# Two buffers in turn for the weighted keys of a head

**Trace summary.** One profiled execution on the slowest core, in us unless ns is written; L12 is line 12 of the kernel. 1 busy time (PEld: TensorE's weight loads), 2 busy tenths in 40 slices (PEclk: granted clock), 3 DMA queues, 4 the chain that ended last, 5 costly groups with the idle time before them and its releaser, 6 DMA issues.

```text
span 263.8 us, 5533 instructions
## 1 busy us (share of the span) xinstructions
PE 238.0 (90%) x1775; PEld 184.7 (70%) x1775; DVE 207.3 (79%) x509; ACT 168.2 (64%) x307; POOL 142.8 (54%) x166
## 2 busy tenths in 40 slices
PE   8996787989889998998999879789998999999994
PEld 8454566767667777767877657577776876779982
DVE  2559999797878979888997998888979676676553
ACT  2733888787877687787778466877778660214321
POOL 1029988877778787687878446778782100000000
PEclk9999999999999999999999999999999999999998
DMA  7950035437262544736354316263444703400002
GB/s 217 370 209 0 0 123 121 172 83 220 81 164 119 119 159 79 212 118 149 123 119 161 80 73 167 102 140 122 119 159 112 209 4 109 211 0 2 0 2 80
DMA packets 13766, 31.73 MB, mean 120 GB/s; under 512 B 1458, under 2 KB 10674, under 8 KB 13490
## 3 DMA queue, kind: packets, MB, share of 16 engines
q1 hardware_dynamic: 13314, 30.82, 38.8%
q10 hardware_dynamic: 432, 0.65, 0.7%
HBM read 19.14 MB, written 12.32 MB: 119 GB/s over the span
## 4 chain that ended last, share of the span: by engine, by line
PE 54%; DVE 18%; issue 13%; ACT 10%; POOL 3%; DVEq 1%; ACTq 0%; POOLq 0%
DVE Pb L554 8%; PE tp L974 6%; PE sc L829 6%; PE pvbank L850 6%; PE pvbank L848 5%; PE sc L831 4%; PE sc L830 4%; ACT Kh L354 4%; PE sc L1060 3%; PE tp L1070 3%; ACT Pb L359 3%; POOL Kl L256 2%; DVE w2s L689 2%; ACT PT L406 2%; DVE kc L498 2%
## 5 line engine op out<-in xcount | busy, mean ns | idle before, releaser
L359 ACT ACTIVATE Pb<-Pb,nbias 128x512 f32<-128x512 f32 x128 | 90.5, 719 | 43.8 <-DVE Pb L554 43.1
L554 DVE TENSOR_SCALAR_CACHE_REDUCE Pb<-sc,col 128x512 f32<-128x512 f32 x128 | 91.3, 737 | 9.3 <-PE sc L831 9.1
L829 PE MATMUL sc<-Kh,Ql 128*128 128x512 f32 x124 | 57.1, 460 | 9.1 <-POOL Kl L256 5.0
L974 PE MATMUL tp<-cst,Pb 128*128 128x128 f32 x332 | 50.2, 274 | 6.7 <-ACT PT L406 6.5
L974 PEld LDWEIGHTS tp<-cst,Pb 128*128 128x128 f32 x332 | 40.0, 140 | 21.2 <-issue 7.1
L256 POOL TENSOR_TENSOR Kl<-kc,Kh 128x512 fp32r<-128x512 f32 x29 | 37.3, 1287 | 32.2 <-ACT Kh L354 32.0
L831 PE MATMUL sc<-Kh,Qh 128*128 128x512 f32 x124 | 48.9, 394 | 0.0
L830 PE MATMUL sc<-Kl,Qh 128*128 128x512 f32 x124 | 48.8, 393 | 0.0
L406 ACT ACTIVATE PT<-tp 128x512 f32<-128x512 f32 x79 | 45.9, 581 | 1.2 <-PE tp L974 1.2
L268 POOL TENSOR_TENSOR td<-ta,tc_ 128x512 f32<-128x512 f32 x31 | 41.2, 1330 | 2.6
L498 DVE SCALAR_TENSOR_TENSOR kc<-Kp,col,td 128x512 f32<-128x512 f32 x31 | 31.2, 1005 | 12.0 <-POOL Kl L256 11.7
(11 more groups left out here) (241 smaller groups left out, 303.3 us busy)
## 6 DMA issues: line engine op xcount, KB each, us to landing
swap<-w2s SPq DMA_DIRECT2D x15, 768.0 KB, 3.3
PT<-swap SPq DMA_DIRECT2D x60, 192.0 KB, 3.8
w1s<-in_w SPq DMA_DIRECT2D x1, 2048.0 KB, 10.1
w2s<-in_w SPq DMA_DIRECT2D x1, 2048.0 KB, 7.8
cst<-in_consts SPq DMA_DIRECT2D x1, 648.0 KB, 5.5
xTs<-in_xT SPq DMA_DIRECT2D x2, 256.0 KB, 3.4
we<-in_wexp SPq DMA_DIRECT2D x2, 256.0 KB, 3.9
b2s<-in_b2row SPq DMA_DIRECT2D x1, 512.0 KB, 10.9
```

The costliest lines, as they stand in the source:

```text
L359: act.activation(Pb[:, k, :], Pb[:, k, :], ACT.Exp, bias=nbias[:, k:k + 1], scale=-1.0)\
L554: dve.tensor_scalar(Pb[:, k, :], SC[k % 4][:, :], cb, None, ALU.subtract, ALU.min, accum_out=nbias[:, k:k + 1]).then_inc(s["mx"], 1)
L829: pe.matmul(SC[k][:, :], ql, Kh[:, h2, :], start=True, stop=False)
L974: mm = pe.transpose(bank[:, k * 128:(k + 1) * 128], Pb[:, u % RING, k * 128:(k + 1) * 128], ident)
```

**Starting point.**

- time, median of 3: 266.44 us
- profiled execution, its own time: 265.81 us
- its span in the trace: 263.8 us
- TensorE (PE) busy: 238.0 us, 90%
- VectorE (DVE) busy: 207.3 us, 79%
- ScalarE (ACT) busy: 168.2 us, 64%
- GpSimd (POOL) busy: 142.8 us, 54%
- granted TensorE clock: 0.997 of full

**Computes.**

```python
scores = jnp.einsum('bhqd,bhkd->bhqk', Q, K) / np.sqrt(dh)
x = scores.transpose(0, 2, 1, 3).reshape(b * s, h, s)
x = lax.conv_general_dilated(x, conv_w, window_strides=(1,), padding=[(1, 1)],
                             dimension_numbers=('NCW', 'OIW', 'NCW'))
x = x + conv_b[None, :, None]
weights = jax.nn.softmax(x.reshape(b, s, h, s).transpose(0, 2, 1, 3), axis=-1)
out = jnp.einsum('bhqk,bhkd->bqhd', weights, V).reshape(b, s, e)
return out @ Wo.T + bo
```

**Modification.** kc gets a second buffer; every reader and writer takes the buffer of the head's parity. The middle tap of a head, which waited until the low half of the head before had been made, now waits for that of two heads before.

```diff
-        kc = sb("kc", [128, S])
+        kc = sb("kc", [128, 2, S])
...
             def low_half(hd, n):
...
-                pool.tensor_tensor(Kl[:, n, :], kc[:, :], Kh[:, n, :].bitcast(f32), ALU.subtract)\
+                pool.tensor_tensor(Kl[:, n, :], kc[:, n, :], Kh[:, n, :].bitcast(f32), ALU.subtract)\
...
             def high_half(hd, n):
                 act.wait_ge(s["kc"], hd + 1)
                 act.wait_ge(s["sc"], QT * (hd - 1))
-                act.activation(Kh[:, n, :], kc[:, :], ACT.Copy).then_inc(s["hi"], 1)
+                act.activation(Kh[:, n, :], kc[:, n, :], ACT.Copy).then_inc(s["hi"], 1)
...
                 dve.wait_ge(s["d"], hd)
-                if isinstance(hd, int) and hd == 1:
+                if not isinstance(hd, int) or hd > 2:
+                    dve.wait_ge(s["lo"], hd - 2)
+                elif hd == 2:
                     dve.wait_ge(s["kl0"], 1)
-                else:
-                    dve.wait_ge(s["lo"], hd - 1)
-                dve.scalar_tensor_tensor(kc[:, :], Kp[:, b, 1:S + 1], w, td[:, n, :], ALU.mult, ALU.add)\
+                dve.scalar_tensor_tensor(kc[:, n, :], Kp[:, b, 1:S + 1], w, td[:, n, :], ALU.mult, ALU.add)\
                     .then_inc(s["kc"], 1)
```

More of the change, by code:

```diff
@@ L290, in group @@
                             pool.wait_ge(s["hi"], hd + 3)
-                            pool.tensor_tensor(Kl[:, j % 2, :], kc[:, :], Kh[:, j % 2, :].bitcast(f32),
+                            pool.tensor_tensor(Kl[:, j % 2, :], kc[:, j % 2, :], Kh[:, j % 2, :].bitcast(f32),
                                                ALU.subtract).then_inc(s["lo"], 1)
@@ L340, in high_first @@
                 act.wait_ge(s["kc"], hd + 1)
-                act.activation(Kh[:, hd, :], kc[:, :], ACT.Copy).then_inc(s["hi"], 1)
+                act.activation(Kh[:, hd, :], kc[:, hd, :], ACT.Copy).then_inc(s["hi"], 1)
             y(0)
@@ L538, in first_head @@
                 dve.wait_ge(s["k0"], 2)
-                dve.scalar_tensor_tensor(kc[:, :], Kp[:, 0, 1:S + 1], col[:, CW + 1:CW + 2], kv[:, :],
+                dve.scalar_tensor_tensor(kc[:, 0, :], Kp[:, 0, 1:S + 1], col[:, CW + 1:CW + 2], kv[:, :],
                                          ALU.mult, ALU.add).then_inc(s["kc"], 1)
@@ L544, in _ @@
             dve.wait_ge(s["hi"], 1)
-            dve.tensor_tensor(Kl[:, 0, :], kc[:, :], Kh[:, 0, :].bitcast(f32), ALU.subtract).then_inc(s["kl0"], 1)
+            dve.tensor_tensor(Kl[:, 0, :], kc[:, 0, :], Kh[:, 0, :].bitcast(f32), ALU.subtract).then_inc(s["kl0"], 1)
             middle_tap(1, 0, 1, 1)
```

**Estimate beforehand.** The prediction took a loop across engines, with TensorE at its centre, to bound the kernel. Gains of 0.5 us at six TensorE waits and 0.2 us at the attention's start gave 266.4 - 0.7 = 265.7 us, range 264.2 to 266.8.

**Outcome.** The kernel now needs 1.0% less time.

The kernel with two buffers takes 264.18 us (median of 8 runs, 263.04 to 265.03) against 266.49 us of the kernel before, run beside it (median of 8). The ratio is 0.9896, 95% interval 0.987 to 0.9923: faster by 1.0%, some 2.8 us by the ratio (the medians themselves are 2.3 us apart). The traced execution after took 265.03 us, its span is 263.1 us.

The account below looks back on a forecast made before the run.

Parts of the forecast that it names:

- its scores were done at about 102.90: at most 0.09 us to win: After the kc at 101.96, the minimum beginning at 102.99 was said to have scores done at 102.90, leaving at most 0.09 us.
- 6 x 0.09 = 0.5 us: Main term of the gain: six TensorE waits for Kl at a head's start, 0.09 us won at each.
- TensorE waits for a Kl at the start of a head six times: Count of places where removing the wait ahead of kc would win time: six, at 0.09 us each.
- Most of the time won meets a later wait: After the kc at 95.79, its 0.86 us wait removed would go into the 0.83 us wait for scores, TensorE being busy.
- Part of the wait turns into a longer instruction, but kc need no longer stand behind the ta: A kc starting under a Kl would run longer, ending about 0.7 us earlier than before, not a full 0.9 us.
- Another 0.2 us for the start of the attention: Allowance of 0.2 us gained at the start of the attention, added to the 0.5 us from TensorE's six waits.
- kc reaches VectorE before Kl begins and holds it up: Kl delayed by up to 0.7 us, TensorE waiting at three or four heads: 268 us; chance of over 0.2% slower 0.11.

**Why the prediction was wrong.**

It forecast 265.7 us with a range of 264.2 to 266.8 us; 264.18 us were measured. The direction was right, the size far too small: 0.7 us were forecast, and the medians differ by 2.3 us, those at a like clock by 3.3 us. All times below are at the high clock, where the kernel before takes 266.37 us.

**The main cause of the gain** is that VectorE works through a fixed list, and in it the weighted keys kc stood ahead of a minimum whose scores lay ready. It counts at the first head of each group of four: in the third heads kc did not wait (but for one), and behind those of the second and fourth TensorE turns to a block of outputs. While kc waited for the low half Kl (0.24 us) and then ran beside GpSimd's next outer tap ta (it took 1.11 us instead of 0.76 us), that minimum was held up, and with it the one after, whose exponential and transposition TensorE, ScalarE and the next Kl depend on. Loosening the wait only in the first head of each group of four, and leaving 10.7 of the 11.7 us of idle time in place, took the kernel from 266.37 to 264.36 us at a like clock. Leaving wait and buffer as they were and putting that kc behind the minimum took it to 263.89 us. Two buffers with the old wait gained nothing (266.25 us). The whole change took 263.04 us.

**The step that failed: "its scores were done at about 102.90: at most 0.09 us to win".** The prediction paired the minimum that began at 102.99 with the score matmul that began at 102.66. It cannot have read those: that matmul's row says 0.39 us, so it ended at 103.05, after the minimum had begun. The 0.24 us that were added are about the distance at which matmuls followed one another (102.43, 102.66, 102.89), not the time until one is done. The minimum read scores ready since 100.77, and could begin 0.7 us earlier; the next one reads those of 102.66 and began at 103.66, 0.61 us after they were done. With the wait loosened, scores done at 102.94 were read at 103.06, so 0.12 us is what must lie between. Hence there were 0.61 - 0.12 = 0.49 us to win at this place, where the prediction had 0.09 us. With the looser wait in the first heads alone, six places gave a step of 0.3 to 0.5 us; one of them was lost again one head later and one gave 0.26 us more, and together they came to 2.1 us in the traces. The term that was put at 6 x 0.09 = 0.5 us should have been some 2 us.

**"TensorE waits for a Kl at the start of a head six times", as the measure of where it counts: wrong, and that six places then gave a step is luck.** The six waits put down to Kl end at 28.01, 43.85, 55.42, 66.79, 79.06 and 102.09 us. Only three of them (55.42, 79.06 and 102.09 us) stand beside the kc of a first head. The first head's kc of 177.46 us won as much, 0.35 us and 0.26 us more one head later, though no wait for Kl is put down there. What marks a place is what follows kc. In the second and fourth heads TensorE turns to the outputs of two heads right after, so that VectorE has nothing to read for a while; there the win is lost. In the first heads no such block follows, and it stays.

**"Most of the time won meets a later wait": right.** After the kc that had waited 0.86 us a minimum had waited 0.83 us for scores; after the change it waits 1.49 us. Removing the waits of the second and fourth heads took 9.8 us of idle time away and gave 0.6 us, with a ratio of 0.9986 (0.9955 to 1.0017), an interval that includes no gain at all; in its trace Kl of head 4 came 0.34 us earlier, and the later ones gained 0.06 us more together.

**"Part of the wait turns into a longer instruction, but kc need no longer stand behind the ta": right.** Where kc had waited 0.86 us and taken 1.10 us, it now takes 1.39 us with no wait, 0.57 us less in all, where about 0.7 us had been forecast. Where it had waited 0.24 us and taken 1.11 us, it takes 0.76 us, and the ta, 0.69 us before, takes 1.14 us. Over the kernel the mean of ta rose from 710 to 983 ns, that of tc_ fell from 1091 to 813 ns: the turns were changed, not the work. The Trainium skill, page "SBUF — State Buffer", section "SBUF: two separate sides", calls the ports that VectorE and GpSimd share an exclusive lock, held for the whole instruction by whichever starts first of a VectorE operation with two SBUF inputs and a GpSimd operation that reads SBUF. The trace of before agrees: a 128x4 operation of VectorE began 0.21 us after a Kl (149.38 after 149.17), took 1.09 us and ended at 150.47, within 0.02 us of that Kl.

**"Another 0.2 us for the start of the attention": too small.** In the first group VectorE was the engine without slack (with all waits loosened but those of the first heads, no idle time is put down to it between 29.2 and 51.8 us), and TensorE had no outputs to make yet. The waits of the heads other than the first gave 0.9 us there (Kl of heads 4, 5 and 6 came 0.36, 0.37 and 0.15 us earlier) and nothing in any later group. With the old wait put back in the first heads alone the kernel took 265.32 us, 1.05 us under the kernel before. So the sum that was put at 0.5 + 0.2 us is 2.1 + 0.9 = 3.0 us by the traces, beside 3.3 us by the times.

**The rival "kc reaches VectorE before Kl begins and holds it up"** did not come about: Kl took 1287 ns in the mean before and 1292 ns after, and the kernel got faster.

**What to carry to other kernels.**

What a removed wait is worth does not go by its length. Look at the next few operations of the same engine: if one of them waits for something else, the win is lost there (9.8 us of idle time removed, 0.6 us gained); if they are ready and lie on the loop that paces the kernel, a short wait costs more than itself, because the operation that comes late also runs beside another engine's next one and everything ready behind it is late too (1.0 us of idle time removed, 2.0 us gained). Then ask whether the operation that waits has to stand ahead of the ready ones at all: moving it back by one in every fourth head gave 2.5 us with no buffer, where the buffer and all the looser waits gave 3.3 us. Before a reader is paired with its producer, see that the producer's row ends before the reader's begins.

**What the runs showed of the hardware.**

The granted clock of TensorE was lower in some executions of each of these programs but one (all four runs with the looser wait in the first heads had 1.000). In the five traces that have it, it fell early in the attention, between 13 and 45 us, and was 0.99 or 1.00 from there on. Windows of after (busy us and count for each engine, granted clock, DMA share, GB/s):

```profile
13.00:26.00 13.00, 10.83 (x39) 6.02 (x38) 9.35 (x12) 5.04 (x9) 6.64 (x7) 0.98 0.30 125
26.00:32.00 6.00, 6.00 (x26) 4.82 (x25) 5.12 (x11) 3.16 (x5) 5.25 (x7) 0.77 0.00 0
32.00:38.00 6.00, 4.13 (x18) 3.17 (x17) 6.00 (x14) 4.56 (x8) 4.19 (x4) 0.80 0.01 4
38.00:45.00 7.00, 6.86 (x36) 5.38 (x34) 7.00 (x19) 6.86 (x13) 5.92 (x8) 0.93 0.53 173
```

and of the kernel before:

```profile
13.00:26.00 13.00, 10.83 (x42) 6.37 (x41) 9.51 (x12) 4.69 (x8) 7.25 (x7) 1.00 0.27 112
26.00:32.00 6.00, 5.23 (x28) 3.98 (x26) 5.98 (x16) 4.77 (x8) 5.49 (x8) 1.00 0.00 0
32.00:38.00 6.00, 4.22 (x23) 3.30 (x24) 6.00 (x14) 4.75 (x9) 5.20 (x6) 1.00 0.14 58
```

TensorE had been busy for 10.83 of the 13 us ahead of it in both, and granted the full clock in one and not in the other. A mean of 0.77 over 26 to 32 us is some 46% of that stretch at the lower of the two levels (1.2 instead of 2.4 GHz). The kernel before took 1.7 us more with a mean clock of 0.987 or less (268.02 against 266.37 us). What makes the clock fall is open, and the mean over the span does not sort every run: at 0.994 the kernel before took from 266.56 to 268.33 us. The 1.7 us are more than half of what the change gains, and as large as the parts that were asked for here; without the clock beside each run the parts could not have been told apart.
